# A graph network's edge product moved beside the attention, and its last stage split in two

### Which function is being tuned?

```python
x = layernorm(x + L0_sage(x, src, dst, ...))
x = layernorm(x + L1_gat(x, src, dst, edge_type, ...))      # attention over 3 relations, 4 heads
x = layernorm(x + L2_gcn(x, src, dst, ...))
# L3:
e = (edge_attr_16 @ We1 + be1) @ We2 + be2                  # 25000 x 16 -> 25000 x 128
msg = relu(e + x[src])
pooled = segment_sum(msg, dst, num_segments=N)
h = (1.0 + eps) * x + pooled
h = relu(bn(h @ Wm1 + bm1)) @ Wm2 + bm2                     # 128 -> 256 -> 128
x = layernorm(x + bn(h))
```

### What was edited?

The product `edge_attr @ We` is no longer made in `gin`. A new class `EdgeProduct` makes it inside `attention`, 49 groups, and stores it in `tab[0]` in DRAM. `attention` and `gat_combine` no longer carry any rows of `Tail`. `gcn` now carries rows 0 to 25088, again in 49 groups. A new stage `last_gather` gathers the source rows, adds the stored product on DVE, stores the sum in `messages`, and carries the other rows of `Tail`, 49 groups of 512. `gin` loads the sum with a plain DMA; it keeps the relu, the segment sum, the dense part and the scatter.

```diff
-TAIL_FIRST, TAIL_SECOND = 25 * 512, 49 * 256
+TAIL_FIRST = 49 * 512
...
+class EdgeProduct:
...
+    def store(self, sp):
+        self.load(sp, 0)
+        self.load(sp, 1)
+        self.load_last(sp)
+        for g in range(self.groups):
+            sp.wait_ge(self.taken, g + 1)
+            sp.dma_start(self.k.tab[0][g * W:(g + 1) * W, :].rearrange("(p j) d -> p (j d)", j=G),
+                         self.out[g % 4][:, :]).then_inc(self.stored[g % 4], 16)
...
+    def on_pe(self, pe, count):
+        for _ in range(count):
...
+                need(pe, self.copied, s - 1)
...
+                for j in range(G):
+                    last = self.nc.tensor.transpose(self.turn_banks[s % 2][0:self.A, j * T:(j + 1) * T],
+                                                    rows[:, j, :], self.k.ident[:, :])
+                last.then_inc(self.turned, 1)
+            if 0 < s <= self.groups:
+                n = s - 1
+                pe.wait_ge(self.copied, n + 1)
+                need(pe, self.taken, n - 1)
+                for j in range(G):
+                    at = slice(j * T, (j + 1) * T)
+                    last = self.nc.tensor.matmul(self.product_banks[n % 2][:, at], self.turned_rows[n % 2][:, at],
+                                                 self.k.we[:, :], start=True, stop=True)
+                last.then_inc(self.multiplied, 1)
...
+    def on_act(self, act, count):
...
+                self.nc.scalar.activation(self.turned_rows[s % 2][:, :], self.turn_banks[s % 2][0:self.A, :],
+                                          ACT.Copy).then_inc(self.copied, 1)
...
+                self.nc.scalar.activation(self.out[n % 4][:, :], self.product_banks[n % 2][:, :],
+                                          ACT.Copy).then_inc(self.taken, 1)
...
-def attention(kit, k, M, out):
+def attention(kit, k, M, edge_attr, E):
...
-        tail = TailInPsum(kit, k, ctx, "att", psum[2:7], 0, TAIL_FIRST)
+        edges = EdgeProduct(kit, k, ctx, edge_attr, E, psum[2:4], psum[4:6])
+        AHEAD, BESIDE, LAST = (9, 4, 6), (7, 6), 2
...
+                edges.on_pe(pe, AHEAD[0])
+                pe.wait_ge(spread_out, 1)
...
+                for guests in AHEAD[1:] + BESIDE:
+                    edges.on_pe(pe, guests)
                     sc.pe_scan(pe)
...
+                for n in range(M // 4):
+                    edges.on_pe(pe, LAST)
+                    pe.wait_ge(factors, n + 1)
...
+                edges.on_pe(pe, edges.groups + 1 - edges.pe_n)
...
-                steps(pe, k.NG, LAG, lambda at: rounds(at, [
-                    (1, tail.turn(pe)), (2, tail.project(pe)), (3, product), (1, tail.hidden(pe)), (1, turn_d), (1, turn_v)]))
+                    (3, product), (1, turn_d), (1, turn_v)]))
...
-        tail = Tail(kit, k, ctx, "gct", B[2:6], TAIL_FIRST + TAIL_SECOND, k.N, G)
+        tail = Tail(kit, k, ctx, "gct", B[2:6], 0, TAIL_FIRST, G)
...
+def last_gather(kit, k, out):
...
+        src_g = Gather(kit, ctx, "lg_src", k.srcp_i, k.tab[3], XS)
+        tail = Tail(kit, k, ctx, "lgt", B, TAIL_FIRST, k.N, G)
...
+                steps(pool, k.NG, LAG, lambda at: rounds(at, [
+                    (1, src_g.fed_stage(pool, lambda g, h, b: [(added, g - 1)]))]))
...
+                steps(sp, k.NG, LAG, lambda at: rounds(at, [
+                    (0, src_g.feed(sp)), (0, tail.load(sp)), (1, load_e), (3, store), (4, tail.store(sp, out))]))
...
+                steps(pe, k.NG, LAG, lambda at: rounds(at, [
+                    (1, tail.turn(pe)), (2, tail.project(pe)), (1, tail.hidden(pe))]))
...
+                steps(act, k.NG, LAG, lambda at: rounds(at, [
+                    (1, tail.copy_x(act)), (2, tail.spread(act)), (1, tail.relu(act, 0)), (1, tail.relu(act, 1))]))
...
+                    nc.vector.tensor_tensor(SUM[b][:, :], XS[b][:, :], EW[b][:, :], ALU.add).then_inc(added, 1)
...
+                steps(dve, k.NG, LAG, lambda at: rounds(at, [(2, tail.add(dve)), (3, tail.scale(dve)), (2, add_e)]))
...
-def gin(kit, k, edge_attr, out, E):
+def gin(kit, k, out):
...
-                steps(pool, k.NG, LAG, lambda at: rounds(
-                    at, [(1, src_g.fed_stage(pool, lambda g, h, b: [(m_sum, g - 1)])), (LAG, put_rows)]))
+                steps(pool, k.NG, LAG, lambda at: rounds(at, [(LAG, put_rows)]))
...
+                def load_s(g, h, b):
+                    need(sp, m_sum, g - 1)
+                    sp.dma_start(tiles(XS[b]), edge_rows(k.messages, g, 0)).then_inc(s_in[b], 16)
...
-                    (0, load_e), (0, src_g.feed(sp)), (2, load_x), (4, load_places)]))
+                    (1, load_s), (2, load_x), (4, load_places)]))
...
-                    for j in range(G):
-                        at = slice(j * T, (j + 1) * T)
-                        nc.tensor.matmul(B[1][:, at], k.we[:, :], EAT[b][:, at], start=True, stop=False)
-                        last = nc.tensor.matmul(B[1][:, at], XS[b][:, at], k.ident[:, :], start=False, stop=True)
-                    last.then_inc(m_sum, 1)
+                    turn(nc, k, B[1], XS[b], m_sum)
...
-                    (3, turn_x), (4, hidden), (3, message), (4, project), (1, turn_e)]))
+                    (3, turn_x), (4, hidden), (3, message), (4, project)]))
...
-                    (4, relu_hidden(0, MA, ma_mul, ma)), (3, copy_x), (2, turned_e), (4, relu_hidden(1, MB, mb_mul, mb)),
+                    (4, relu_hidden(0, MA, ma_mul, ma)), (3, copy_x), (4, relu_hidden(1, MB, mb_mul, mb)),
                     (3, relu_message), (4, spread)]))
```

More of the change, by code:

```diff
@@ L1460, in hosted @@
[L1460 to L1468, removed]
 def two_streams(eng, n1, n2, lag, body):
@@ L1776, in _, with __init__, load, load_last @@
                     (3, take), (2, subtract), (3, select([0, 1])), (1, flow_back), (3, select([2, 3]))]))
-def attention(kit, k, M, out):
+class EdgeProduct:
+    def __init__(self, kit, k, ctx, edge_attr, E, turn_banks, product_banks):
+        self.kit, self.k, self.nc, self.edge_attr, self.E = kit, k, kit.nc, edge_attr, E
+        self.A = edge_attr.shape[1]
+        self.groups = k.NG
+        self.PART = 8
+        self.full = k.NG - 1
+        self.rows = [kit.sb(f"ep_rows{b}", [T, self.PART, G, self.A], F32, ctx) for b in range(2)]
+        self.last_rows = kit.sb("ep_last_rows", [T, G, self.A], F32, ctx)
+        self.turned_rows = [kit.sb(f"ep_turned_rows{b}", [self.A, W], F32, ctx) for b in range(2)]
+        self.out = [kit.sb(f"ep_out{b}", [T, W], F32, ctx) for b in range(4)]
+        self.turn_banks, self.product_banks = turn_banks, product_banks
+        self.clear, self.turned, self.copied, self.multiplied, self.taken = (
+            kit.sem(f"ep_{n}") for n in "clear turned copied multiplied taken".split())
+        self.parts = -(-self.full // self.PART)
+        self.row_in = [kit.sem(f"ep_row_in{i}") for i in range(self.parts)]
+        self.last_in = kit.sem("ep_last_in")
+        self.stored = [kit.sem(f"ep_stored{i}") for i in range(4)]
+        rest = E - self.full * W
+        self.whole, self.odd = rest // G, rest % G
+        self.pe_n = self.act_n = 0
+    def load(self, sp, i):
+        if i < self.parts:
+            a, b = i * self.PART, min(self.full, (i + 1) * self.PART)
+            need(sp, self.turned, (i - 1) * self.PART)
+            sp.dma_start(self.rows[i % 2][:, 0:b - a, :, :].rearrange("p g j a -> p g (j a)"),
+                         self.edge_attr[a * W:b * W, :].rearrange("(g p j) a -> p g (j a)", p=T, j=G)
+                         ).then_inc(self.row_in[i], 16)
+    def load_last(self, sp):
+        sp.wait_ge(self.clear, 1)
+        at = self.full * W
+        if self.whole:
+            sp.dma_start(self.last_rows[0:self.whole, :, :].rearrange("p j a -> p (j a)"),
+                         self.edge_attr[at:at + self.whole * G, :].rearrange("(p j) a -> p (j a)", j=G)
+                         ).then_inc(self.last_in, 16)
+        if self.odd:
+            sp.dma_start(self.last_rows[self.whole:self.whole + 1, 0:self.odd, :].rearrange("p j a -> p (j a)"),
+                         self.edge_attr[at + self.whole * G:self.E, :].rearrange("(p j) a -> p (j a)", j=self.odd)
+                         ).then_inc(self.last_in, 16)
+    def store(self, sp):
[6 more added lines that the diff above has]
+                         self.out[g % 4][:, :]).then_inc(self.stored[g % 4], 16)
+            if g % self.PART == self.PART - 1:
+                self.load(sp, g // self.PART + 2)
+        for b in range(4):
+            sp.wait_ge(self.stored[b], 16 * ((self.groups - b + 3) // 4))
+    def on_pe(self, pe, count):
+        for _ in range(count):
+            s = self.pe_n
+            self.pe_n += 1
+            if s < self.groups:
+                if s < self.full:
+                    pe.wait_ge(self.row_in[s // self.PART], 16)
+                else:
+                    pe.wait_ge(self.last_in, 16 * ((1 if self.whole else 0) + (1 if self.odd else 0)))
+                need(pe, self.copied, s - 1)
```

(163 more changed lines are left out.)

35 lines of the change are left out of this document (7 added, 28 removed).

### What did one profiled run look like?

The page is one execution under the profiler, slowest core; times in us unless marked ns, Lnnn a source line. Parts: engine busy times, 40 slices in busy tenths (PEclk is TensorE's granted clock), DMA queues, the critical chain, the costliest instruction groups (busy, mean ns, idle before and its releaser), DMA issues. The chain is left out here.

```text
span 2831.1 us, 62629 instructions
## 1 busy us (share of the span) xinstructions
PE 2274.0 (80%) x12841; PEld 1721.1 (61%) x12927; DVE 1969.9 (70%) x5149; ACT 1836.3 (65%) x7126; POOL 1706.6 (60%) x1802
## 2 busy tenths in 40 slices
PE   1599999999995656699977878897888869788886
PEld 1276666676664656455555678885666646555554
DVE  6689999999996888699975445554777823333333
ACT  0389999999994666555546657665777734444443
POOL 1177677677774777577724322225666557777776
PEclk9599999999997999799988999999999978898888
DMA  1078888888885777455521268885666622222221
GB/s 35 16 225 270 263 267 261 264 270 260 268 270 164 202 197 201 124 147 147 148 63 65 72 176 228 227 226 156 203 203 199 196 63 69 72 70 72 69 72 54
DMA packets 586428, 463.77 MB, mean 164 GB/s; under 512 B 104785, under 2 KB 482760, under 8 KB 586330
## 3 DMA queue, kind: packets, MB, share of 16 engines
q1 hardware_dynamic: 541992, 375.11, 43.5%
q0 software_dynamic: 43904, 87.26, 11.8%
q10 hardware_dynamic: 462, 0.60, 0.1%
HBM read 233.76 MB, written 231.34 MB: 164 GB/s over the span
## 5 line engine op out<-in xcount | busy, mean ns | idle before, releaser
L962 POOL DMA_INDIRECT dn_XD<-x,dn_ends x196 | 192.6, 983 | 156.5 <-DMA x_own<-dn_XD 106.9
L840 POOL DMA_INDIRECT gi_XS<-tab,gi_src_now x196 | 206.3, 1052 | 102.8 <-issue 58.5
L822 POOL DMA_INDIRECT gc_XS<-tab,gc_src_now x196 | 202.4, 1033 | 102.2 <-PE gc_bank L759 60.8
L962 POOL DMA_INDIRECT dn_XS<-x,dn_ends x196 | 203.4, 1038 | 98.5 <-DMA dn_ends<-ends_i 52.0
L1041 PE MATMUL dn_bank<-pair_mix,dn_YT 128*128 128x256 f32 x784 | 197.0, 395 | 60.4 <-DVE dn_YT L1146 60.4
L2165 POOL DMA_INDIRECT out<-gi_OUT,gi_now x196 | 207.2, 1057 | 59.7 <-issue 59.1
L877 ACT ACTIVATE dn_sp_square<-dn_Y 128x128 f32<-128x128 f32 x784 | 230.5, 303 | 2.0 <-DVE dn_Y L1177 1.8
L822 POOL DMA_INDIRECT s_XS<-tab,s_src_now x196 | 191.4, 977 | 56.2 <-issue 45.1
L822 POOL DMA_INDIRECT ga_XS<-tab,ga_src_now x196 | 186.2, 950 | 62.1 <-issue 56.7
L1041 PEld LDWEIGHTS dn_bank<-pair_mix,dn_YT 128*128 128x128 f32 x784 | 142.0, 191 | 98.6 <-DVE dn_YT L1146 83.1
L857 DVE TENSOR_TENSOR_SCAN gi_AG<-same,gi_AG,gi_MS 128x512 f32<-128x512 f32 (+1 forms) x48 | 61.7, 1285 | 199.8 <-ACT gi_MS L2262 199.8
(11 more groups left out here) (426 smaller groups left out, 8003.1 us busy)
## 6 DMA issues: line engine op xcount, KB each, us to landing
dn_X<-x SPq DMA_DIRECT2D x98, 256.0 KB
tab<-dn_X1R SPq DMA_DIRECT2D x98, 256.0 KB
tab<-dn_H1R SPq DMA_DIRECT2D x98, 256.0 KB
tab<-dn_X2R SPq DMA_DIRECT2D x98, 256.0 KB
tab<-dn_X3R SPq DMA_DIRECT2D x98, 256.0 KB
x_own<-dn_XD SPq DMA_DIRECT2D x98, 128.0 KB
tab<-dn_HR SPq DMA_DIRECT2D x98, 128.0 KB
s_XD<-tab SPq DMA_DIRECT2D x49, 256.0 KB
```

The source lines that it names most:

```text
L822: pool.indirect_dma_start(self.bufs[b][:, j * T:(j + 1) * T], None, self.table, bass.IndirectOffsetOnAxis(ap=self.now[b][:, j:j + 1], axis ...
L840: pool.indirect_dma_start(self.bufs[b][:, j * T:(j + 1) * T], None, self.table, bass.IndirectOffsetOnAxis(ap=self.now[b][:, j:j + 1], axis ...
L962: pool.indirect_dma_start(buf[b][:, j * T:(j + 1) * T], None, x, bass.IndirectOffsetOnAxis(ap=ends[b][:, j, which:which + 1], axis=0)).the ...
```

### How fast was the old version?

| | |
|---|---|
| median of 3 runs | 2843.73 us (2841.14 to 2843.75) |
| the profiled execution | 2832.77 us, its span 2831.1 us |
| busy share of the span | PE 80%, DVE 70%, ACT 65%, POOL 60% |
| a gather issue on POOL, `gi_XS` / a scatter issue, `out` | 1052 ns / 1057 ns on average, 196 of each, 0.30 us between two |
| one period of `gin`, from one `gi_MA` relu to the next | 2509.09 to 2519.97 us |
| in it: relu of `gi_MA`, copy to `gi_XDT`, relu of `gi_MB` on ACT | 0.78, 0.59 and 0.75 us |
| DVE, mean of one in `gat_combine`: weighing, scan, scaling of a group | 812, 1280 and 692 ns |
| PE, mean of one matmul instruction 128x128 in `gin`'s neighbour `gcn` | 275 ns, pipelined |

### What did the forecast say?

The prediction took VectorE's chain to bound attention and in-order rings to pace both halves of the split last stage: 2844 - 75 (attention) - 68 (combine) + 164 (last stage) = 2865 us, range 2808 to 2915.

### Faster or slower?

New time over old: 1.0084, so slower.

The changed kernel takes 2865.16 us (median of 4, 2864.58 to 2868.61), the kernel before 2842.43 us beside it: ratio 1.0084, 95% interval 1.0066 to 1.0101. The change makes the kernel slower, by 23 us between the two medians and by 0.8% in the ratio.

A forecast was written before the change was run, and what follows sets the result against it.

The forecast's parts named there:

- Attention falls by 75 us, bound by VectorE's chain of about 130 us: Attention stage: without its 25 dense groups, VectorE's chain becomes the bound, about 130 us with hops, 75 us less.
- The combine stage falls by 68 us, from 5.8 to 4.4 us per step: Combine stage: loses half a dense group per step, so steps go from 5.8 to 4.4 us, 68 us less.
- The floor from DMA: Combine stage: 1.05 MB per step, scaling 214 GB/s at a share of 0.76, gives an estimated 3.9 us per step.
- The last stage costs 164 us more, since both halves run at rings of the in-order lists and not at POOL's 5.3 us: Last stage split in two: gather 328 us and scatter 392 us, together 720 against about 556, 164 us more.
- the ring of relus, copy, scan, sum and squares: Scatter part: ScalarE's and VectorE's lists form a ring, 5.5 us plus 2.0 us, 7.5 us per step.
- the ring named: Gather part: second relu, projection, add, squares and root, two relus; 5.9 us with hand-overs, taken as 6.2 us per step.
- low estimate of the gather half: Gather part: 6.2 us per step, 304 us, with filling and a stop 328 us.
- high one of the scatter half: Scatter part: 49 steps of 7.5 us make 368 us, with filling 392 us.
- POOL alone still wants about 5.3 us in each step of either half, and neither can gain on it: Last stage's two parts: 392 gathers and scatters spread over both, POOL wanting about 5.3 us per step, so neither gains.
- The total of 2865 us: Whole kernel: 2865 us predicted, range 2808 to 2915; faster 0.27, same 0.08, slower 0.65.

### Why the total was right and two of its three terms were not

**The outcome and its cause.** The change makes the kernel about 23 us slower (2842.43 to 2865.16 us, ratio 1.0084). Three stages move. The last stage, once one part of 560.1 us at POOL's pace of 10.7 us per step, is now two parts of 348.9 and 378.5 us, 167 us more: their 49 steps each take 6.8 and 7.2 us on average, and the two together are longer than one step of 10.7. The combine stage, rid of its dense rows, gives back 125.8 us. The attention stage gives back only 10.8 us although it lost 25 dense groups, because TensorE ran at 1.2 GHz nearly throughout it (granted clock 0.52). This last item decides the sign: with the edge product padded from 16 to 128 rows, and nothing else changed, attention took 132.2 us instead of 189.7 and the kernel 2797.48 us, ratio 0.9858, faster than before the change. So the cause is two things together: the pace of the two halves, and a low clock that swallowed the gain meant to pay for it.

**"Attention falls by 75 us, bound by VectorE's chain of about 130 us": wrong.** It fell by 10.8 us. The step that failed is the bound: TensorE's edge product had no term in the forecast, neither for its work nor for its clock, and it was TensorE that ended the stage. VectorE's chain took 151 us, since it waited for TensorE among slow edge groups, and 38 us of leftover edge groups followed. The granted clock was 0.52 over the stage, 0.50 even where TensorE was busy for 20 of 20 us; with 128-row products it was 0.84, the chain took 122 us and the stage 132.2 us, close to the bound that had been forecast. The Trainium skill, "TensorE: Matmul & The Clock Gate", section "Part 1: The HAM clock gate (the "warmup" mystery)", says that the clock follows how busy the array has been and that activity releases the throttle. These traces do not agree for 16-row matmuls: at 20 of 20 us busy the clock stayed at 0.50, where 128-row products at 9.66 of 10 us had 1.00, and the measurement decides.

**"The combine stage falls by 68 us, from 5.8 to 4.4 us per step": right in direction, the term mis-sized by half.** It fell by 125.8 us, to 174.5 us. The step before the change was read rightly: from scan to scan it is 5.74 us. The step after it was put too long: it is 3.26 us, and 49 times the 1.14 us between 4.4 and 3.26 is 56 of the 58 us missed. The floor from DMA had been given as 3.9 us; 1.05 MB at 214 GB/s over a share of 0.76 is 3.7 us, and it was then raised to 4.4 without a row for the raise. The stage in fact moved 295 GB/s at a share of 1.01. Whether DMA alone sets the 3.26 us is not shown: in the middle of the stage, 1645 to 1790 us, TensorE was busy for 137 of 145 us.

**"The last stage costs 164 us more, since both halves run at rings of the in-order lists and not at POOL's 5.3 us": right, and shown for both halves that POOL is not the pace.** Measured +167.3 us. (A ring is a chain of steps on several engines that comes back to its start: each waits for the one before it or stands behind it in its engine's list.) In the scatter part the ring of relus, copy, scan, sum and squares was put at 7.5 us and is 7.06; with two of four scatters left out the part stayed at 376.8 us. In the gather part the ring named was not the one that paced it. The forecast had second relu, projection, add, squares and relus, 5.9 and then 6.2 us; the steps took 6.83 us, paced by a load that the forecast had left out: the rows of the dense part are loaded when the add of two groups before has read their buffer, the load takes 3 us, and projection and add stand behind the transposes of those rows. With the projection moved ahead of those transposes the steps took 6.18 us, which is the size forecast, the part fell from 348.9 to 319.4 us and the kernel to 2826.35 us (ratio 0.9963). A low estimate of the gather half (328 us, 21 too low) and a high one of the scatter half (392 us, 14 too high) made most of the sum fit; the old stage, put at 556 us, had 566 in the row used and takes 560.1 us from its first to its last instruction.

**"POOL alone still wants about 5.3 us in each step of either half, and neither can gain on it": right, but it was not the comparison that mattered.** What matters is where the dense rows go. With the split undone and the 24,912 dense rows of the gather part put into the combine stage the last stage took 544.1 us, 183 less, and the combine stage 213.5 more; the kernel took 2888.69 us (ratio 1.0186). So of these two homes for the dense rows the split is the cheaper, by 30 us. What the gather part would take without dense rows no run shows.

**The total of 2865 us** was met to the microsecond by luck: the misses in attention (64 us too hopeful) and in combine (58 us too careful) cancelled. The direction was right only because attention missed its forecast: with attention as forecast and the rest as measured, the stages would have summed to 34 us less than before the change.

What stays open: in the scatter part, the ring of ScalarE and VectorE and the one through the load of XD (the node rows) both have about 7.1 us; only the last steps, 6.93 us apart without loads, hint that the load adds about 0.2. No run opened either. Also open is what about 16 rows keeps the clock low: the runs show that padding the product does away with it, and that widening the transposes as well adds nothing; no run widened the transposes alone.

### What carries over to other kernels?

Before a stage is split to take work off its busiest engine, write down for each half the ring that its in-order lists form, loads with their 3 us included, and compare the sum of both steps with the one step before. Put a matmul's rows beside its duration: a stage whose matmuls have few contraction rows may run at half clock although TensorE is busy. Zeros in the unused rows cost 6 us of POOL's time at the start of the stage here and gave 57 us. And give every engine of a stage a term, the one that takes on new work above all: the term that was missing here was the one that ended the stage.

### What did the runs show of the hardware that was not expected?

- 16-row matmuls and the small transposes that feed them, TensorE busy 20 of 20 us: granted clock 0.50. The same matmuls with 112 rows of zeros: 0.84 over the stage, 1.00 where TensorE was busy for 9.66 of 10 us, at 297 ns against 423 ns each.
- Transposes with 16 stationary columns beside 128-row products did not hold the clock down: 0.84 with them, 0.83 with 128 columns.
- Four streams of 256 KB loads and stores ran at 295 GB/s with a DMA share of 1.01 in the combine stage, where the kernel before moved 214 GB/s at 0.76.
- A 256 KB load of rows took 2.95 us from issue to the instruction that waited for it with the DMA share at 0.64 in the gather part, and 3.25 to 3.33 us with the share at 0.33 in the scatter part. With the share at 1.01, in the combine stage, such loads landed 4.6 to 4.7 us after their issue (median).
